# Decoder layer on one core: projection ahead of the transposes, its add behind the low parts, expert rows weighted on GpSimd

**Profile.** One profiled execution on the slowest core, in us unless ns is written; L12 is line 12 of the kernel. 1 busy time (PEld: TensorE's weight loads), 2 busy tenths in 40 slices (PEclk: granted clock), 3 DMA queues, 4 the chain that ended last, 5 costly groups with the idle time before them and its releaser, 6 DMA issues.

```text
span 742.7 us, 10999 instructions
## 1 busy us (share of the span) xinstructions
PE 700.6 (94%) x3562; PEld 582.4 (78%) x3562; DVE 513.9 (69%) x1089; ACT 350.4 (47%) x1042; POOL 98.9 (13%) x105
## 2 busy tenths in 40 slices
PE   8999899998999989999999999999999997898886
PEld 7878688886887768888887888887888876676664
DVE  3773867777616787767679677678676567577676
ACT  4444655554334354544455454357444346445341
POOL 0174300000111221011011011011020000001000
PEclk9999999999999999999999999999999998999998
DMA  9888500003234548324235443343633133111101
GB/s 328 308 268 258 196 3 1 1 0 128 86 127 150 169 150 261 118 88 133 89 115 160 151 141 99 99 141 96 216 114 106 66 114 99 52 44 49 58 15 56
DMA packets 69997, 90.14 MB, mean 121 GB/s; under 512 B 4224, under 2 KB 47232, under 8 KB 69952
## 3 DMA queue, kind: packets, MB, share of 16 engines
q1 hardware_dynamic: 65344, 81.18, 34.0%
q10 hardware_dynamic: 4608, 8.39, 3.0%
HBM read 62.29 MB, written 27.26 MB: 121 GB/s over the span
## 4 chain that ended last, share of the span: by engine, by line
PE 79%; DVE 9%; issue 5%; DMA 2%; ACT 2%; POOL 2%; SPq 0%; POOLq 0%; DVEq 0%; ACTq 0%
PE bank L877 20%; PE bank L808 18%; PE bank L632 14%; PE bank L946 6%; PE bank L998 6%; PE bank L778 5%; PE bank L973 4%; PE bank L623 1%; DMA raw<-in_L_attn_Wo 1%; DVE probs L1728 1%; PE bank L745 1%; DVE negmax L1710 1%; PE bank L711 1%; DVE forms L1341 1%; PE bank L667 1%
## 5 line engine op out<-in xcount | busy, mean ns | idle before, releaser
L877 PE MATMUL bank<-regA,oT 128*128 128x512 f32 x768 | 182.6, 391 | 1.4 <-DVE oT L1341 1.4
L877 PEld LDWEIGHTS bank<-regA,oT 128*128 128x128 f32 x768 | 143.1, 188 | 31.2 <-DVE oT L1341 1.8
L1268 ACT ACTIVATE probs<-bank,negmax 128x128 f32<-128x128 f32 x256 | 90.1, 377 | 43.9 <-DVE negmax L1710 43.9
L808 PE MATMUL bank<-xnT,forms 128*128 128x512 f32 x384 | 97.2, 397 | 3.6 <-DVE qbuf L1544 2.9
L1028 ACT CAST oT<-bank 128x512 fp32r<-128x512 f32 x64 | 37.6, 588 | 106.3 <-PE bank L998 103.3
L808 PEld LDWEIGHTS bank<-xnT,forms 128*128 128x128 f32 x384 | 70.0, 188 | 19.1 <-DVE qbuf L1544 4.6
L808 PE MATMUL bank<-regC,forms 128*128 128x512 f32 x288 | 74.9, 398 | 0.7 <-DVE qbuf L1544 0.7
L632 PE MATMUL bank<-regC,xnT 128*128 128x512 f32 x256 | 68.4, 399 | 0.0
L1028 ACT CAST pT<-bank 128x512 fp32r<-128x512 f32 x64 | 35.1, 592 | 69.7 <-PE bank L973 69.4
L998 PE MATMUL bank<-pT,v_ring 128*128 128x512 f32 x192 | 51.1, 403 | 17.0 <-issue 17.0
L946 PEld LDWEIGHTS bank<-k_ring,qbuf 128*128 128x128 f32 x512 | 63.2, 194 | 2.7
(11 more groups left out here) (148 smaller groups left out, 1091.4 us busy)
## 6 DMA issues: line engine op xcount, KB each, us to landing
q_dram<-qbuf SPq DMA_DIRECT2D x32, 512.0 KB, 2.9
qbuf<-q_dram SPq DMA_DIRECT2D x31, 512.0 KB, 4.6
raw<-in_L_attn_Wo SPq DMA_DIRECT2D x8, 1024.0 KB, 8.0
raw<-in_L_xattn_Wo SPq DMA_DIRECT2D x4, 2048.0 KB, 10.0
wq_raw<-in_L_xattn_Wq SPq DMA_DIRECT2D x16, 512.0 KB, 4.3
k_ring<-keys_dram SPq DMA_DIRECT2D x32, 128.0 KB, 3.3
v_raw<-vals_dram SPq DMA_DIRECT2D x64, 64.0 KB, 3.4
rawk<-in_L_xattn_Wv SPq DMA_DIRECT2D x4, 512.0 KB, 3.9
```

Source lines behind the costliest of these rows:

```text
L808: last = nc.tensor.matmul(k_bank[:, :], forms[:, p[1], a, i, c, :], right(b)[:, c, :], start=j == 0, stop=j == 5)
L877: last = nc.tensor.matmul(bank[7][:, :], oT[:, a, h, :], wo[:, b, h, :], start=h == 0 and i == 0, stop=h == GH - 1 and i == 2)
L1268: last = nc.scalar.activation(probs[:, bb, p, :], bank[bb][:, p * P:(p + 1) * P], ACT.Exp, bias=negmax[:, bb, p:p + 1], accum_out=rowsum[: ...
```

**Old kernel.**

| what | before |
|---|---|
| time, median of 3 runs | 746.28 us |
| profiled execution: its time, its span | 744.54 us, 742.7 us |
| TensorE busy in the span | 700.6 us (94%) |
| VectorE, ScalarE, GpSimd busy | 513.9, 350.4, 98.9 us |
| TensorE busy in 340 to 420, 420 to 500 us | 79.27, 80.00 us |
| TensorE busy in 580 to 640, 640 to 743 us | 53.02 of 60, 83.03 of 103 us |
| granted clock in 580 to 640, 640 to 743 us | 0.94, 0.97 |
| TensorE in the memory stage waits for scaled ScalarE rows (line 745) | 2.2 us, once |
| TensorE ahead of the first query pair waits for ScalarE (the last keys) | 0.7 us, once |
| chain of waits, 560 to 743 us: projection, "issue", values product | 24.8%, 14.3%, 8.2% |

**Computes.**

```python
x = x + memory_attention(layernorm(x), ...)      # 8 used heads: (elu(q) + 1) @ M / den, @ Wo.T
x = x + cross_attention(layernorm(x), ctx, ...)  # 32 query heads, 4 key/value heads, softmax over 128 keys, @ Wo
x = x + router(layernorm(x), ...)                # logits (64 experts), softmax, top 8 weights:
# out = flat * w_sum + w_dense @ expert_bias
```

**Modification.**

- PE: in steps without a pair the projection was issued as six heads ahead of the transposes and two behind them; now all eight stand ahead in every step.
- VectorE: where no pair is left, the projection is added behind the two low parts of the transposed probabilities. In each group's first step the eight low parts of the projection's weights are split over three places, and ScalarE's high parts over two.
- GpSimd: in the last group it makes the low parts of the values (`v_low`) and `e_xn * weight + resid` of experts 0 to 4, in two operations in place of VectorE's single one. `add_mix` takes the place of `scale_expert` in the step.
- Lead: the low parts of the projection's weights stand behind the sums of the query pair; the wait for the last keys stands behind the first product.
- Memory stage: the value weights are loaded earlier into the other raw slot and split inside the last memory steps; one `add_memory` moves one iteration back; two small loads are issued by ScalarE.

The diff without the semaphore's declaration, the added slot argument in calls, and the mirror of `wkv_low` in ScalarE's `wkv_high`:

```diff
@@ -403,19 +404,19 @@
                 sp.dma_start(ctx_raw[:, 2 * i:2 * i + 2, :], ctx_tiles[:, 2 * i:2 * i + 2, :])\
                   .then_inc(ctx_loaded[i], 16)
 
-            def load_wkv(w, halves=(0, 1)):
+            def load_wkv(w, raw, halves=(0, 1)):
 
                 for i in halves:
-                    sp.dma_start(wkv_raw[:, w, 2 * i:2 * i + 2, :], (wv_rows, wk_rows)[w][:, 2 * i:2 * i + 2, :])\
+                    sp.dma_start(wkv_raw[:, raw, 2 * i:2 * i + 2, :], (wv_rows, wk_rows)[w][:, 2 * i:2 * i + 2, :])\
                       .then_inc(wkv_loaded[w][i], 16)
 
             sp.dma_start(ctx_raw[:, 0, :], ctx_tiles[:, 0, :]).then_inc(ctx_loaded[0], 16)
-            load_wkv(0, (0,))
+            load_wkv(0, 0, (0,))
             sp.dma_start(ctx_raw[:, 1, :], ctx_tiles[:, 1, :]).then_inc(ctx_loaded[4], 16)
-            load_wkv(0, (1,))
+            load_wkv(0, 0, (1,))
             for i in range(1, 4):
                 load_ctx(i)
-            load_wkv(1)
+            load_wkv(1, 1)
             for i in range(4):
                 sp.dma_start(resid[:, 2 * i:2 * i + 2, :], x_tiles[:, 2 * i:2 * i + 2, :])\
                   .then_inc(x_loaded[i], 16)
@@ -427,11 +428,7 @@
                   .then_inc(wqa_loaded[i], 16)
             sp.wait_ge(tr_done, tr("ctx", NT - 1) + 1)
             for m in range(MH):
-                if m == 5:
-                    sp.wait_ge(tr_done, tr("wqa", 3) + 1)
-                    sp.dma_start(bq_all, bq_heads.broadcast_to([P, MH, P])).then_inc(rows_loaded, 16)
-                    sp.dma_start(z_all, attn_z.rearrange("(a m) n -> a m n", a=1).broadcast_to([P, MH, P]))\
-                      .then_inc(rows_loaded, 16)
+                if m == 6:
                     sp.wait_ge(tr_done, tr("mem", EARLY - 1) + 1)
                     sp.dma_start(mem[:, :, :], mem_heads[:, MH // 2:MH, :]).then_inc(mem_loaded, 16)
                 if m >= 2:
@@ -460,8 +458,7 @@
             sp.wait_ge(tr_done, tr("wo", MH - 1) + 1)
             sp.dma_start(wq_raw[:, :, :], wq_rows[:, :, 0:2 * P]).then_inc(wq_loaded, 16)
             sp.wait_ge(rden_ready, 2 * NT)
-            for w in range(2):
-                load_wkv(w)
+            load_wkv(1, 0)
             load_pair(1)
             for r in range(3):
                 sp.wait_ge(kv_written[r], kv_count(r, 32))
@@ -594,7 +591,30 @@
 
             for p in range(PAIRS):
                 form_sums(p)
-            for k in range(2 + NT, 2 + 2 * NT):
+
+            def v_low(g, t):
+                pool.wait_ge(v_hi, 8 * g + t + 1)
+                nc.gpsimd.tensor_tensor(v_ring[:, t % 2, :, 1, :], v_raw[:, t % 2, :, :],
+                                        v_ring[:, t % 2, :, 0, :].bitcast(F), ALU.subtract).then_inc(v_lo, 1)
+
+            def scale_expert(e):
+
+                if e >= 2:
+                    pool.wait_ge(out_written[e % 2], 16 * (e // 2))
+                pool.wait_ge(e_sum_ready, e + 1)
+                nc.gpsimd.tensor_tensor(e_out_of(e), e_xn_of(e), top[:, e % 2, 2, 2:3].broadcast_to([P, D]),
+                                        ALU.mult).then_inc(e_weighted, 1)
+                pool.wait_ge(e_weighted, e + 1)
+                nc.gpsimd.tensor_tensor(e_out_of(e), e_out_of(e), resid[:, e, :], ALU.add).then_inc(e_scaled, 1)
+
+            for t in range(1, NT):
+                if t >= 3:
+                    scale_expert(t - 3)
+                if t >= 2:
+                    root(NT + t)
+                if t < NT - 1:
+                    v_low(KV - 1, t + 1)
+            for k in range(2 * NT, 2 + 2 * NT):
                 root(k)
 
 
@@ -843,13 +863,13 @@
                 pe.wait_ge(q_summed, 7 * p[0] + 4)
                 pair_product(p, Z, S4, lambda b: x_block(1, 1, b))
 
-            for k in (6, 7):
-                pe.wait_ge(mm_act, mm_act_count(mm("klat", k)))
-            pe.wait_ge(sig_lo, 2 * NT)
+            pe.wait_ge(mm_act, mm_act_count(mm("klat", 6)))
             for p in range(LEAD + 1):
                 pair = (p, p % 2)
                 product_1(pair)
                 if p == 0:
+                    pe.wait_ge(mm_act, mm_act_count(mm("klat", 7)))
+                    pe.wait_ge(sig_lo, 2 * NT)
                     pe.wait_ge(t_lo, 2)
                 product_6(pair)
                 if p == LEAD:
@@ -864,13 +884,12 @@
                 product_5(pair)
                 product_3(pair)
 
-            def project(g, t, release, heads=range(GH)):
+            def project(g, t, release):
 
                 n = 8 * g + t
-                if heads[0] == 0:
-                    pe.wait_ge(oT_lo, 2 * n + 2)
-                    pe.wait_ge(proj_added, n + 1)
-                for h in heads:
+                pe.wait_ge(oT_lo, 2 * n + 2)
+                pe.wait_ge(proj_added, n + 1)
+                for h in range(GH):
                     if t == 0:
                         pe.wait_ge(wo_lo, 8 * g + h + 1)
                     for i, (a, b) in enumerate(PARTS):
@@ -957,12 +976,11 @@
                     product_6(pair)
                 elif pair:
                     product_4(pair)
-                early = range(GH) if pair else range(GH - 2)
                 if not first_step:
                     if t == 0:
-                        project(g - 1, 7, True, early)
+                        project(g - 1, 7, True)
                     else:
-                        project(g, t - 1, False, early)
+                        project(g, t - 1, False)
                 if last_group and t >= 2:
                     expert_transposes(t - 2)
                 if last_group and t >= 3:
@@ -985,8 +1003,6 @@
                 elif pair:
                     product_5(pair)
                     product_3(pair)
-                else:
-                    project(g - (t == 0), (t - 1) % 8, t == 0, range(GH - 2, GH))
                 pe.wait_ge(v_lo, n + 1)
                 for bb in range(2):
                     pe.wait_ge(pT_lo, 2 * n + bb + 1)
@@ -1143,6 +1159,10 @@
                     x_high(i + 1)
                 if i:
                     memory_wq(i - 1)
+                if i == 4:
+                    act.dma_start(bq_all, bq_heads.broadcast_to([P, MH, P])).then_inc(rows_loaded, 16)
+                    act.dma_start(z_all, attn_z.rearrange("(a m) n -> a m n", a=1).broadcast_to([P, MH, P]))\
+                       .then_inc(rows_loaded, 16)
                 if i == NT - 1:
                     memory_wq(i)
                 if 0 <= i - 3 < EARLY:
@@ -1187,8 +1207,10 @@
             for i in range(2 * NT + 4):
                 if i < 2 * NT + 2:
                     memory_step(i)
-                else:
-                    wkv_high(i - 2 * NT - 2, wkv2, 2)
+                if i in (2 * NT, 2 * NT + 1):
+                    wkv_high(0, wkv2, 2, 1, (2 * (i % 2), 2 * (i % 2) + 1))
+                if i == 2 * NT + 2:
+                    wkv_high(1, wkv2, 2, 0)
                 if output_in(i):
                     latent_high(output_in(i) - 1)
 
@@ -1280,11 +1302,8 @@
                     summed_high(pair + 1, slot)
                 if t == 0 and not first_step:
                     act.wait_ge(wo_loaded, 16 * g + 16)
-                    for h in range(GH):
-                        if h < GH - 1:
-                            act.wait_ge(wo_used, (GH - 1) * (g - 1) + h + 1)
-                        else:
-                            act.wait_ge(proj_done, 8 * g)
+                    for h in range(4):
+                        act.wait_ge(wo_used, (GH - 1) * (g - 1) + h + 1)
                         wo_high(g, h)
                 if last_group and t >= 2:
                     save_expert_xn(t - 2)
@@ -1300,6 +1319,10 @@
                     act.wait_ge(pv_done, 2 * n + bb + 1)
                     high(oT[:, 0, :, bb * S:(bb + 1) * S],
                          bank[4 + bb][:, :].rearrange("p (h s) -> p h s", h=GH)).then_inc(oT_hi, 1)
+                if t == 0 and not first_step:
+                    act.wait_ge(proj_done, 8 * g)
+                    for h in range(4, GH):
+                        wo_high(g, h)
                 if t % 2 == 0 and has_pair(g, t + 3):
                     direct_high(pair + 2, (slot + 1) % 2)
                 if last_group and t == 1:
@@ -1500,11 +1523,15 @@
             for i in range(2 * NT + 4):
                 if i < 2 * NT + 2:
                     memory_step(i)
-                else:
-                    wkv_low(i - 2 * NT - 2, wkv2, (i - 2 * NT) * KC)
+                if i == 2 * NT:
+                    add_memory(output_in(i - 1))
+                if i in (2 * NT, 2 * NT + 1):
+                    wkv_low(0, wkv2, 2 * KC, 1, (2 * (i % 2), 2 * (i % 2) + 1))
+                if i == 2 * NT + 2:
+                    wkv_low(1, wkv2, 3 * KC, 0)
                 if output_in(i):
                     x_low(tr("latent", output_in(i) - 1), output_in(i) - 1)
-                if output_in(i) is not None:
+                if output_in(i) is not None and i != 2 * NT - 1:
```

(58 more changed lines are left out.)

**Estimate beforehand.** TensorE was taken to bound the kernel up to about 600 us, then a chain through VectorE, ScalarE and TensorE. Terms 10.5 + 1.5 + 1 + 1.5 + 3 + 2.5 = 20 us, from 746.3 to 726 us, range 718 to 736.

**Outcome.** Change in run time: -3.2%.

The changed kernel took 720.81 us (720.71 to 722.16), the kernel before beside it 745.13 us: ratio 0.9677, 95% interval [0.9653, 0.9702], 24.3 us less. Its profiled execution has a span of 719.1 us, 23.6 us under that of before.

The account below looks back on a forecast made before the run.

Parts of the forecast that it names:

- The wait between projection and add holds the last group's steps.: Last group's steps: VectorE idles 3.15 us before adding the projection, then TensorE idles 1.43 us before the values product.
- 2.1 us in each of five steps, 10.5 in all, after 0.7 us that GpSimd takes back: Five last-group steps: values product starts 2.8 us earlier, GpSimd delays the root some 0.7, leaving about 2.1 each, 10.5 together.
- Its 2.8 us a step ahead of GpSimd's share: Last group's steps: the values product starts 2.8 us earlier, before the some 0.7 us that GpSimd takes back.
- Both halves, heads in front and add behind, are one cause.: Steps without a pair: projection in front and add behind the low parts together start the values product 2.8 us earlier.
- Work moved to GpSimd as a cost only, 0.7 us a step.: Last group: GpSimd's two 512-wide operations ahead of the root take an estimated 2.9 us, making it some 0.7 us late.
- The way to 750 us: GpSimd holds each root back 3 us or more and split weights stall every group's first step; chance of slower 0.04.
- The step before, 1.5 us; the two plain ones, 1 together.: Step before the five, where nothing is weighted yet, gains 1.5 us; the two plain steps gain 1.
- Group 3's first step gains only 1.5 us, as half of the weights' low parts move ahead of the next row maxima.: Group 3's first step idles 4.12 us; four split low parts delay the next maxima some 2.8, so 1.5 us counted.
- Up to about 600 us TensorE is fed without a gap, so moved work is worth nothing there.: Kernel up to about 600 us: TensorE is the bound, fed without a gap, so moved work is worth nothing.
- 3 us from the leading pairs, of 3.6 that they wait for VectorE.: Leading pairs wait 3.6 us for VectorE; with the weights' low parts behind the sums, 3 should go.
- Memory stage and last keys, 2.5 us.: Memory stage's 2.2 us wait and the 0.7 us at the last keys, counted together as 2.5 us gained.

**Why the prediction was right, and where it was wrong.**

The forecast was 726 us, 20 us less than 746.3, with a range of 718 to 736. Measured were 720.8 us, 24.3 us less than the 745.1 of the kernel before beside it.

The main cause of the gain is the place of the last two heads of the projection. In the nine steps that have no query pair left, they stood behind the transposes. VectorE adds the projection early in its list, so it idled 3.15 us until they were done, and all that it does behind the add came late: the low parts that release the values product, and with them the next step's row maxima. With the projection whole ahead of the transposes the add finds it ready. With that edit alone the kernel before took 729.07 us in place of 743.39: 14.3 of the 24 us. The last group's step fell from 14.35 us to 11.7, which is the sum of TensorE's own pieces.

In the changed kernel the order is worth more than that. With the heads and the add both put back it took 738.6 us, against 719.4 for the whole change (its ratio times the kernel before of the same runs): 19.2 us. Part of that is a gain that the split of the weights makes in group 3 only with the order changed.

Step by step:

- **The wait between projection and add holds the last group's steps.** Right. With the heads and the add both put back, the nine waits of 1.43 us ahead of the values product returned, and the step took 14.4 us.
- **2.1 us in each of five steps, 10.5 in all, after 0.7 us that GpSimd takes back.** The wait was the right one, the term too small. Measured were 12.7 us from the scores of group 3, tile 3, to the end, and 2.75 us in a step once it repeats (14.35 to 11.6). The two GpSimd operations were put at 2.9 us from a 256-wide row and took 2.4 us with the gap between them (1.04 and 1.29), so the root came 0.3 us late, not 0.7. More to the point, the step came to be bound by TensorE, so a root late by 0.3 us costs nothing. That was not in the forecast, which left the chain with VectorE and the softmax. Its 2.8 us a step ahead of GpSimd's share come near the 2.75 by luck: 14.35 less 2.8 lies just under the 11.6 us that TensorE's pieces add up to, and these are what set the step.
- **Both halves, heads in front and add behind, are one cause.** The heads in front are enough: with only the add put back ahead of the low parts the kernel took 718.96 us, no slower than the whole change at 719.4. The add behind is not: with only the heads put back it took 726.9 us and 12.7 us a step, 11.7 us better than with both put back but 7.5 short of the whole: the values product no longer waits, but VectorE does, 1.43 us, now behind the low parts.
- **Work moved to GpSimd as a cost only, 0.7 us a step.** It gains nothing, as forecast, but the cost does not show either: with all of it back on VectorE the kernel took 719.3 us against 719.4. VectorE had idle time for it both under the root and ahead of the low parts. The way to 750 us, GpSimd holding each root back by 3 us or more and the split weights stalling every group's first step, did not come about: the root was 0.3 us late, and the first steps of groups 1 and 2 got 1.0 us shorter.
- **The step before, 1.5 us; the two plain ones, 1 together.** Nearly right: 1.4 us for tile 2 of group 3; 0.4 us for tile 7 of group 2. The other plain step, tile 1 of group 3, is part of the next item.
- **Group 3's first step gains only 1.5 us, as half of the weights' low parts move ahead of the next row maxima.** Too small. The first two steps took 27.9 us before and 23.8 after, 4.1 us less. The delay was there, as waits of 1.34 and 0.68 us in the second step, 2.0 in place of 2.8. What the term left out are the slow matmuls, which went with the long wait: before, the clock granted was 0.59 in the 6 us behind it, afterwards 1.00. The gain is that of the split and of the order together. With the split undone alone the two steps took 26.9 us, 3.0 more; with the order put back and the split kept they took 27.8, so that without the order the split gains nothing there.
- **"Up to about 600 us TensorE is fed without a gap, so moved work is worth nothing there."** Wrong by 2 us. The profile had 79.27 us busy of 80 in the stretch 340 to 420, and the timeline of the kernel before shows one wait in the first step of group 1:

```profile
396.36 1.63 PE L998 MATMUL bank<-pT,v_ring 128*128 128x512 f32 x6 [0.73 <-issue]
```

  That step took 14.58 us before and, without the wait, 13.58 in the changed kernel; group 2 had the same wait. With the weights' parts put back in one piece both steps took 1.0 us more again, so the split is worth 2.0 us there.
- **3 us from the leading pairs, of 3.6 that they wait for VectorE.** Wrong, and the largest miss: 0.3 us came of it. The 3.6 us were misread: 2.9 of them are waits for VectorE, and 0.7 is the wait for the last keys, which another term counts as well. And the saving was made and given back. Up to the first scores the lead gained 2.4 us; then, in group 0's first step, TensorE waited 1.97 us for VectorE, where it had waited 0.66 and 0.58 before, and the granted clock was 0.72 in the 6 us behind that: 2.1 us were lost. About 0.8 of these are the clock's: in the kernel with heads and add put back, whose list is the same here, the wait was 1.96 us, the granted clock stayed at 1.00, and the step took 13.94 us in place of 14.74. The changed kernel's chain of waits at that place:

```profile
264.98 0.73 POOL diff L581
...
267.36 1.07 POOL wq_raw L589
...
269.87 1.19 DVE negmax L1741 x2
271.06 0.60 DVE qbuf L1571
...
271.71 2.27 PE bank L828 x6
```

  The sum that TensorE waits for (`qbuf`) stands behind the row maxima and the low parts of the next pair's weights in VectorE's list, and the low parts behind four sums of GpSimd, 3.45 us in a row (264.98 to 268.43). A faster lead then only meets this chain earlier. That was read from the trace and not tried.
- **Memory stage and last keys, 2.5 us.** The size was right, in part by luck. The first product behind the keys of the latents no longer waits 0.73 us, and these keys end 1.9 us earlier. But the memory stage's wait of 2.2 us did not simply go. Timelines of TensorE, before and then changed:

```profile
171.60 0.66 PE L745 MATMUL bank<-ident,sig 128*128 128x128 f32 x4 [2.17 <-ACT sig L1182]
...
172.45 7.34 PE L778 MATMUL bank<-regB,regA 128*128 128x512 f32 x24
```

```profile
171.12 0.66 PE L643 MATMUL bank<-ident,xn 128*128 128x128 f32 x4 [1.13 <-DVE xn L1386]
171.53 5.72 PE L798 MATMUL bank<-regB,regA 128*128 128x512 f32 x24
```

  In its place stand waits for VectorE of 1.13 and, behind the 24 matmuls, 0.41 us. Most of the gain is the clock: these matmuls took 7.34 us at a granted clock of 0.77 before, and 5.72 us at 1.00 afterwards. No kernel was run with this part alone.

The six terms as measured in the traces: five steps of the last group 12.7, the step before 1.4, one of the two plain steps 0.4, group 3's first step with the other plain one 4.1, leading pairs 0.3, memory stage and last keys 2.6. With the 2.0 that no term had, that is 23.5 us of the 23.6 by which the spans differ. The total came nearer than its terms partly by luck: the 2.7 us too much for the lead stand against 2.2, 2.6 and 2.0 too little elsewhere.

**What to carry to other kernels.**

When steps change from fed to starved (here, the last query pair gone), look at what each engine's list waits for in order, not only at the wait of the busiest engine: an add that nobody needs soon held up low parts and row maxima, because it stood ahead of them and waited for the end of an accumulation. Move the producer forward or the consumer back, and try each alone, as one of them may be all that is needed. Count what a long wait costs with the slow matmuls behind it, and once a step's chain is TensorE's own pieces, relieving VectorE is worth nothing more.

**What the runs showed of the hardware.**

- VectorE's 128x512 product of two SBUF operands took 0.69 us alone and 1.02 us when it started under a GpSimd operation of two operands; one that was running when GpSimd's operation started took 0.69. With the work back on VectorE and GpSimd idle in those places, all ten from 642 to 700 us took 0.69. The Trainium skill, page "SBUF — State Buffer", section "SBUF: two separate sides", says that VectorE and GpSimd share one pair of ports as a lock, held by whichever starts first for its whole instruction, and that this covers a VectorE operation with two SBUF inputs against a GpSimd operation that reads SBUF. The trace agrees in direction and in who gives way; the delay of 0.33 us is less than the 0.47 us for which GpSimd's operation still ran (646.96 to 647.43).
- The Trainium skill, page "Perfetto Trace Analysis", section "Optimizing Scalar/DVE Operations", says that offloading between those two engines might not help. The runs agree in the outcome: 719.3 us with the work on VectorE and 719.4 with it on GpSimd, no measurable difference. The cause in this kernel is that TensorE's own pieces set the step of 11.6 us either way.
- TensorE's granted clock fell toward 1.2 GHz behind a wait: 0.59 and 0.50 in the 6 us behind waits of 4.12 and 3.56 us, where six 128x512 matmuls took 2.90 us in place of 1.63. Behind waits of 1.01 and 1.43 us the six took 1.63 us.
- Between these, the length of the wait did not settle it: at the same place in group 0's first step the granted clock was 0.72 in the 6 us behind a wait of 1.97 us in the changed kernel, and 1.00 behind one of 1.96 us in the kernel with heads and add put back, where six matmuls took 1.66 us in place of 2.27.
